# Resident products on TensorE during its waits, and probabilities turned by ordinary products, in a perceiver layer on eight cores

## What was changed

TensorE multiplies numbers that lie in SBUF already, into PSUM banks that hold nothing of use at that time, at six places behind the last pair (16, 2, 6, 3, 14 and 2 products of 512 columns) and, five products at a time, behind the turning of each of the last five groups of the preparation. The probabilities of self-attention are turned by ordinary products with the identity into 32-bit PSUM, where the transposes wrote 16-bit numbers before. And ScalarE copies the turned output of self-attention ahead of two pieces of the weights' splitting, which it did before the copy.

```diff
@@ -737,6 +737,9 @@
                         last.then_inc(turned, 1)
+                    if g >= 4:
+                        wait_split(pe, 1, 0)
+                        keep_busy(nc, psS[:, 0, 0:512], XT_hi[:, 0, :], BUSY_GROUP)
@@ -932,6 +935,17 @@
+def keep_busy(nc, bank, operand, count):
+
+    for _ in range(count):
+        nc.tensor.matmul(bank, operand[:, 0:P], operand[:, 0:512], start=True, stop=True)
+
+
+BUSY_GROUP = 5
+
+
+BUSY_NORM, BUSY_TURNED, BUSY_SUMS, BUSY_MERGED, BUSY_NORM2, BUSY_TURNED2 = 16, 2, 6, 3, 14, 2
@@ -1027,9 +1041,6 @@
-        def turned_psum(t, buf, dt):
-            return t[:, buf, :].bitcast(dt)[:, 0:2 * NLAT]
@@ -1126,7 +1137,7 @@
-                nc.scalar.copy(PT_lo[:, g % 2, :], turned_psum(psL, g % 2, F16)).then_inc(rests_copied, 1)
+                nc.scalar.copy(PT_lo[:, g % 2, :], psL[:, g % 2, :]).then_inc(rests_copied, 1)
@@ -1137,10 +1148,10 @@
             nc.scalar.activation(a_spare[:, 0:1], ident[:, 0:1], ACT.Sqrt)
+            act.wait_ge(o_turned, 1)
+            nc.scalar.copy(MT[:, :, :], psH[:, 0, 0:DC * OWN].rearrange("p (c n) -> p c n", c=DC)).then_inc(o_copied, 1)
             experts.high(nc, act, experts.EARLY, TURN_LAG)
             experts.high(nc, act, experts.EARLY + 1, 0)
-            act.wait_ge(o_turned, 1)
-            nc.scalar.copy(MT[:, :, :], psH[:, 0, 0:DC * OWN].rearrange("p (c n) -> p c n", c=DC)).then_inc(o_copied, 1)
@@ -1187,7 +1198,7 @@
-                nc.vector.tensor_copy(PT_hi[:, g % 2, :], turned_psum(psH, g % 2, BF16)).then_inc(heads_copied, 1)
+                nc.vector.tensor_copy(PT_hi[:, g % 2, :], psH[:, g % 2, :]).then_inc(heads_copied, 1)
@@ -1218,11 +1229,13 @@
+            keep_busy(nc, psO[:, :], experts.first, BUSY_NORM)
             pe.wait_ge(y_ready, 1)
...
                 last.then_inc(turned, 1)
+            keep_busy(nc, psO[:, :], experts.first, BUSY_TURNED)
             pe.wait_ge(weights.loaded, weights.LOADS)
@@ -1260,8 +1273,8 @@
-                    nc.tensor.transpose(turned_psum(psH, g % 2, BF16)[:, to], heads[:, 2 * a + 1:2 * (a + P):2], ident_b[:, :])
-                    last = nc.tensor.transpose(turned_psum(psL, g % 2, F16)[:, to], PL[:, g % BUFS, to], ident_h[:, :])
+                    nc.tensor.matmul(psH[:, g % 2, to], heads[:, 2 * a + 1:2 * (a + P):2], ident_b[:, :], start=True, stop=True)
+                    last = nc.tensor.matmul(psL[:, g % 2, to], PL[:, g % BUFS, to], ident_h[:, :], start=True, stop=True)
@@ -1290,10 +1303,12 @@
+            keep_busy(nc, psS[:, 0, :], experts.first, BUSY_SUMS)
             pe.wait_ge(o_ready, 1)
...
             last.then_inc(o_turned, 1)
+            keep_busy(nc, psS[:, 0, :], experts.first, BUSY_MERGED)
             pe.wait_ge(o_copied, 1)
@@ -1593,10 +1608,12 @@
+            keep_busy(nc, psR[:, :], experts.first, BUSY_NORM2)
             pe.wait_ge(z_ready, 1)
...
             last.then_inc(turned, 1)
+            keep_busy(nc, psR[:, :], experts.first, BUSY_TURNED2)
             pe.wait_ge(turned_copied, 1)
```

## The computation

```python
def cross(x, lat, ...):                       # x: context (4, 4096, 256), lat: (4, 256, 256)
    x, lat = layer_norm(x, g_m, b_m), layer_norm(lat, g_l, b_l)
    q = lat @ Wq                              # 16 heads of 64
    k, v = split(concatenate([x, lat], 1) @ Wkv, 2)
    return merge(softmax(q @ k.T * 64 ** -0.5) @ v) @ Wout
def self_attn(x, ...):                        # 16 heads of 16, 256 keys
    Q, K, V = (circulant(x, c, b) for c, b in ...)
    return circulant(merge(softmax(Q @ K.T * 16 ** -0.5) @ V), wo_c, wo_b)
def ffn(x, ...):                              # 16 experts, 4 of them chosen, and a shared one
    logits = x @ gate_w.T
    g = scatter(softmax(logits at top_k(logits + expert_bias, 4)))
    return shared(x) + sum(g[:, e:e + 1] * (silu(x @ w1[e].T) * (x @ w3[e].T)) @ w2[e].T for e in range(16))
x = x + cross(ctx_1024, layernorm(x), ...)
x = x + self_attn(layernorm(x), ...)
x = x + ffn(layernorm(x), ...)
```

## The kernel as it stood

| | before |
|---|---|
| median of 3 runs | 614.17 us (613.27 to 690.22) |
| the profiled execution's own time | 612.94 us |
| its span (first to last instruction) | 610.4 us, the slowest of 8 cores (609.3 to 610.4) |
| TensorE matmuls busy | 548.1 us (90%) |
| VectorE busy | 480.9 us (79%) |
| ScalarE busy | 396.5 us (65%) |
| GpSimd busy | 191.4 us (31%) |
| mean granted TensorE clock of the cores | 0.950 to 0.969 |

### Its profile

How to read it: one execution, slowest core, us unless ns; L and a number is a source line. 1 busy time by engine, 2 the same in 40 slices (tenths; PEclk the granted TensorE clock), 3 DMA queues, 4 the chain that set the end, 5 groups by cost and what they waited for, 6 DMA issues and landing times. The chain is left out here.

```text
span 610.4 us, 16279 instructions; the slowest of 8 cores (609.3 to 610.4 us)
## 1 busy us (share of the span) xinstructions
PE 548.1 (90%) x6538; PEld 427.8 (70%) x6538; DVE 480.9 (79%) x717; ACT 396.5 (65%) x809; POOL 191.4 (31%) x238
## 2 busy tenths in 40 slices
PE   0359999999999999999999999999999996885786
PEld 0345689579857976896688579768976895664784
DVE  6997878878877978798879779877988775564786
ACT  0785676568667856775686668567756663472774
POOL 5103720561075017303710560075027301130222
PEclk9858999999999999999999999999999999765999
DMA  7833621451155025412621451163015201970000
GB/s 194 231 49 91 143 80 28 113 121 55 36 131 135 15 60 137 119 27 69 151 69 28 117 116 56 38 140 87 2 45 132 60 2 49 283 237 1 2 3 9
DMA packets 48490, 52.85 MB, mean 87 GB/s; under 512 B 7584, under 2 KB 35616, under 8 KB 47904
## 3 DMA queue, kind: packets, MB, share of 16 engines
q1 hardware_dynamic: 48416, 51.83, 34.0%
HBM read 23.36 MB, written 0.13 MB: 38 GB/s over the span
## 5 line engine op out<-in xcount | busy, mean ns | idle before, releaser
L663 DVE TENSOR_TENSOR PL<-PR 128x1024 f16<-128x1024 f32 x136 | 166.4, 1228 | 39.5 <-ACT PR L497 38.5
L650 DVE TENSOR_REDUCE maxes<-psS 128x2 f32<-128x1024 f32 x128 | 150.8, 1220 | 31.6 <-PE psS L806 31.6
L497 ACT ACTIVATE PR<-psS 128x1024 f32<-128x1024 f32 x136 | 139.8, 1028 | 45.6 <-PE psS L818 45.5
L380 POOL TENSOR_TENSOR K_lo<-Kf,K_hi 128x512 f16<-128x512 f32 x56 | 64.6, 1154 | 250.2 <-ACT Kf L463 226.6
L387 POOL TENSOR_TENSOR VP<-Vf,VP 128x256 f16<-128x256 f32 x136 | 92.3, 679 | 44.5 <-ACT VP L490 30.8
L829 PE MATMUL psK<-VP,PR 128*128 128x129 f16 x1088 | 84.6, 220 | 0.2 <-ACT PR L497 0.2
L818 PE MATMUL psS<-QA,KS 128*128 128x256 f16 x544 | 81.9, 273 | 0.9
L818 PE MATMUL psS<-QB,KU 65*128 65x256 f16 x544 | 80.6, 272 | 0.0
L829 PEld LDWEIGHTS psK<-VP,PR 128*128 128x128 bf16 x1088 | 71.5, 98 | 6.4 <-ACT PR L497 1.9
L724 PE MATMUL psV<-Wqkv_hi,XT_hi 128*128 128x128 f16 x544 | 75.0, 219 | 0.7
L724 PE MATMUL psV<-Wqkv_lo,XT_hi 128*128 128x128 f16 x544 | 74.8, 219 | 0.0
(11 more groups left out here) (261 smaller groups left out, 854.3 us busy)
## 6 DMA issues: line engine op xcount, KB each, us to landing
W_late<-in_experts SPq DMA_DIRECT2D x11, 768.0 KB, 13.3
KS<-K_hi SPq DMA_DIRECT2D x64, 128.0 KB, 2.3
KS<-K_lo SPq DMA_DIRECT2D x64, 128.0 KB, 2.4
KU<-K_hi SPq DMA_DIRECT2D x64, 128.0 KB, 2.4
W_early<-in_experts SPq DMA_DIRECT2D x6, 768.0 KB, 5.0
W_early<-in_ctx SPq DMA_DIRECT2D x4, 1024.0 KB, 11.5
Wqkv_raw<-in_L_xattn_Wkv SPq DMA_DIRECT2D x16, 128.0 KB, 2.7
Wqkv_raw<-in_L_xattn_Wq SPq DMA_DIRECT2D x8, 128.0 KB, 2.3
```

Of the source, the lines that this page charges most:

```text
L380: nc.gpsimd.tensor_tensor(K_lo[:, slot, cols], Kf[:, u % 2, 0:unit_width(u)], K_hi[:, slot, cols], ALU.subtract).then_inc(k_lo2, 1)
L497: nc.scalar.activation(PR[:, buf, :], psS[:, buf, :], ACT.Exp, scale=S_SCALE).then_inc(probs, 1)
L650: nc.vector.tensor_reduce(maxes[:, u, 2 * i:2 * i + 2], guesses[:, 2 * i:2 * i + 2, :], AX.X, ALU.max).then_inc(guess_read, 1)
L663: nc.vector.tensor_tensor(PL[:, buf, :], PR[:, buf, :], hi, ALU.subtract).then_inc(rest, 1)
```

## Measured

The edit saved 1.4% of the run time.

| | before | after |
|---|---|---|
| median | 613.72 us | 605.07 us |
| ratio, 95% interval | | 0.9864 [0.9842, 0.9887] |
| the profiled execution's own time | 612.94 us | 605.09 us |
| its span | 610.4 us | 603.4 us |
| spans of the eight cores | 609.3 to 610.4 | 601.6 to 603.4 |

What follows compares the result with a forecast made beforehand. The prediction took TensorE at half clock to limit self-attention and the mixture's start, VectorE the preparation; the eight pairs, most of the span, stay unchanged. Gains of 1.5 + 2.7 + 2.2 + 0.6 = 7.0 us gave 607.2 us, between 603.0 and 611.0.

Steps and rivals of the forecast that it cites:

- the eight attention steps of self-attention: Self-attention's steps: at full clock VectorE replaces TensorE as the limit; 1.5 us counted as gained of perhaps 3.5 us.
- The dearer copy: Self-attention's eight copies out of 32-bit PSUM: an estimated 0.27 us more on VectorE for each.
- Behind the steps: ScalarE's copy and TensorE's projection after self-attention's steps: new order saves 1.7 us, full clock 1.0 us, together 2.7 us.
- At the mixture's start: Turning, router and first two experts: full clock speeds their products and ends VectorE's routing chain earlier, 2.2 us together.
- In the preparation: Late groups' turning: slack and a rising clock absorb the added products; VectorE bounds the stretch, 0.6 us gained.
- The way to slower: Clock stays at half, added products overrun their waits and copies cost more: 621 us; slower by over 2% given 0.02.

## Review

### Why the prediction was right in direction and size, and where it missed

The forecast was 607.2 us in a range of 603.0 to 611.0; measured were 605.07 us, 0.9864 [0.9842, 0.9887] of the time before.

**The main cause.** In the kernel before, TensorE was granted half its clock in the preparation, in self-attention's projections behind the wait for the first layer norm (0.50 from 520 to 525 us), and from about 549 us through the second norm into the first experts (0.50 from 560 to 565 us). Products of numbers that lie in SBUF, put into its waits, keep or raise the clock, so that the work behind them runs at full speed. With all of these products left out and the rest of the change kept, the kernel took 611.53 us, 0.9972 of the time before: they bring about 6.6 of the 8.3 us. Leaving out only the 16 at the mixture's start cost 3.0 us, those of the preparation 0.9 us (not resolved). The rest, 1.7 us, is ScalarE's order, which alone shortened its stage from 4.98 to 3.38 us.

**That the eight attention steps of self-attention would gain 1.5 us was wrong.** The prediction took it that TensorE would be at full clock there, with VectorE's work as the next limit. The steps took 21.3 us before and 21.4 after. The clock fell to half in their middle in both kernels, and stayed there although TensorE was hardly idle. Two things failed. Turning by ordinary products did not keep the clock: with transposes put back, the eight steps took 21.1 us and the kernel 604.06 us, the same or slightly less. And the next limit was not the sum of VectorE's work but a round through three engines. VectorE's scaling of the maxima, 0.17 us when free, took up to 1.00 us before and 0.97 after and ended each time with GpSimd's subtraction; the exponentials wait for the scaling, and the next subtraction for them. That round takes 2.20 us a step in both kernels from the fifth step to the seventh. The dearer copy (0.68 us against 0.42, as was estimated) has a part in it: with transposes and the cheap copy put back, the fifth scaling took 0.17 us on all cores instead of 0.82 to 0.97, and after it TensorE at half clock set the pace on most cores, 2.55 us a step. What a full clock through all eight steps would give was not measured. The Trainium skill says in "TensorE: Matmul & The Clock Gate", Part 4 (PE-mode transpose), that transposes in that mode do not count as busy time of TensorE in the same way, and that the full clock does not engage for them. One would expect from it that ordinary products in their place help; in this case's steps they did not, at 0.50 from 535 to 540 us. The copy follows what the Trainium skill says in "VectorE: DVE Perf Modes", "Why PSUM operands drop a tier": a 32-bit source in PSUM is read at the plain rate, a 16-bit one at up to twice that. The trace agrees in direction: 0.68 us against 0.42 for 512 numbers.

**The missed term: self-attention's projections.** The prediction had no term for the stretch from the first norm to the first scores. It ran at 0.50 before and took 7.1 us, now 5.3. This 1.8 us takes the place of the 1.5 us that the steps didn't give, so the sum came out near by luck, by two errors that cancel. With the 16 and 2 products around the first norm left out, the stretch took 7.2 us again, while the kernel's time rose by only 0.5 us by the ratios (not resolved). Part of the 2.0 us came back behind the steps, where the clock had returned in time on six of eight cores and not on four; the rest stays open.

**Behind the steps, 2.7 us were forecast and 2.4 measured.** The mechanism was right: the order of ScalarE alone gave 1.6 us (forecast 1.7), the clock the rest, but not on every core. On cores 3 to 6 the clock was back in time and the stage took 2.2 us instead of 5.0; on the others the six products ran at half clock, took 2.7 us in a wait of 1.9, and held up the turning by half a microsecond. The kernel's time is that of the slowest core, which is one of those.

**At the mixture's start, 2.2 us were forecast and 3.05 measured.** The clock worked as was said: the wait for the first expert's gate fell from 1.41 to 0.21 us. What was missing is the table load of 1.28 us for the gates' exponential. Before, on six of eight cores, ScalarE was held by the second expert until the logits were ready, and the load came behind them. Now it gets there 1.3 us early and loads while VectorE works. With a copy that waits for the logits put ahead of the load, the exponential came 1.5 us later (1.28 of it the load) and the kernel took 606.43 us, 0.9889 of the time before, against 0.9864. With the load behind the logits the stage still took 8.07 us against 9.63 before; with the 0.2 us of the added copy taken off, the clock's own part is an estimated 1.8 us, less than the 2.2 forecast.

**In the preparation, 0.6 us were forecast and 0.76 measured.** VectorE's work there did not move, as was said; the gain lies in the first two projections, which now run at full clock.

**The way to slower did not come,** because its premise failed: the clock was back before the 14 products began, and they took 3.18 us, not 6.0, in a wait of 4.0. On four cores it had come back only some 2 us before them. A trace of it was there behind the eight steps, as told above.

### What to carry to other kernels

Where an engine's clock falls in its waits, as TensorE's did here, look for short dependent stages behind a wait, and price them at both clocks. Idle products in the wait cost nothing here as long as they ended inside it; to be safe they should fit at the lower clock as well. Count a stage faster only once the operations of the other engines are followed through one step: busy time hides an operation that is stretched because it waits for another engine. And when a stage gets faster, look at table loads near its end: one that was exposed may go into a wait, or come out of it.

### What the runs showed of the hardware that was not expected

TensorE stayed at half clock for ten microseconds in which it was never idle. This is core 3 of the changed kernel:

```profile
core 3: us, PE busy (x) PEld busy (x) DVE busy (x) ACT busy (x) POOL busy (x), PEclk, DMA share, GB/s
530.00:535.00 5.00, 5.00 (x38) 3.40 (x37) 4.89 (x8) 3.55 (x13) 3.51 (x4) 0.50 0.95 287
535.00:540.00 5.00, 5.00 (x49) 3.82 (x48) 3.54 (x7) 3.55 (x13) 2.08 (x2) 0.50 0.99 312
```

Its work there was score products over 32 rows, ordinary products with an identity and products with the values of 16 or 32 columns. The clock fell between 528 and 534 us in the kernel before, in the changed one and in each variant, whether it had been half or full when the projections ran. In the changed kernel it came back at about 543 us on four cores and only at 548 to 549 us on the other four of the same execution. What of this work fails to hold the clock was not isolated, and stays open.
